# Filling products of the identity at three more places of a two-layer decoder

**Trace summary.** The page is one execution under the profiler, slowest core; times in us unless marked ns, Lnnn a source line. Parts: engine busy times, 40 slices in busy tenths (PEclk is TensorE's granted clock), DMA queues, the critical chain, the costliest instruction groups (busy, mean ns, idle before and its releaser), DMA issues.

```text
span 231.0 us, 3689 instructions; the slowest of 8 cores (228.4 to 231.0 us)
## 1 busy us (share of the span) xinstructions
PE 218.6 (95%) x1473; PEld 191.8 (83%) x1473; DVE 102.8 (44%) x268; ACT 89.6 (39%) x217; POOL 18.2 (8%) x22
## 2 busy tenths in 40 slices
PE   6699998988999999999989999998999999999994
PEld 6696786865898989999788998887889898999883
DVE  3439997885514057857564433664270100000000
ACT  3016896432332652002311626765257222331230
POOL 6000045081000000000500000000000000000000
PEclk9999899989999999999997998999999999898999
DMA  6999999651203694445960186300044479879100
GB/s 119 314 323 335 278 364 335 224 194 78 92 0 91 250 294 143 182 182 189 323 218 3 61 302 220 146 3 0 9 176 182 139 247 356 278 265 294 64 3 20
DMA packets 7297, 42.12 MB, mean 182 GB/s; under 512 B 936, under 2 KB 1536, under 8 KB 2928
## 3 DMA queue, kind: packets, MB, share of 16 engines
q1 hardware_dynamic: 6992, 41.41, 53.2%
q10 hardware_dynamic: 288, 0.48, 0.7%
HBM read 41.77 MB, written 0.11 MB: 181 GB/s over the span
## 4 chain that ended last, share of the span: by engine, by line
PE 77%; DVE 13%; DMA 3%; ACT 2%; POOL 2%; issue 1%; SPq 0%; DVEq 0%
PE bank L172 69%; DMA ring<-w_qk 3%; PE bank L1048 2%; DVE kz L514 2%; PE bank L795 2%; POOL prob L225 2%; DVE xn L455 1%; DVE prob L526 1%; DVE cT L507 1%; DVE split_lo L483 1%; PE bank L767 1%; DVE mx L525 1%; PE bank L175 1%; DVE xn L456 1%; PE bank L174 1%
## 5 line engine op out<-in xcount | busy, mean ns | idle before, releaser
L172 PEld LDWEIGHTS bank<-xT,ring 128*128 128x128 f32 x592 | 72.8, 203 | 3.7 <-DMA ring<-w_qk 2.0
L172 PE MATMUL bank<-xT,ring 128*128 128x112 f32 x592 | 73.6, 287 | 2.1 <-DMA ring<-w_qk 1.7
L172 PE MATMUL bank<-ring,hT 128*112 128x256 f32 x196 | 45.5, 385 | 0.0
L172 PEld LDWEIGHTS bank<-ring,hT 128*112 128x112 f32 x196 | 34.3, 180 | 6.9
L433 ACT ACTIVATE hT<-bank,cb_sb 128x112 f32<-128x112 f32 x64 | 17.2, 361 | 31.7 <-PE bank L172 31.7
L753 DVE SCALAR_TENSOR_TENSOR X<-bank,share,X 112x256 f32<-112x256 f32 x8 | 3.9, 484 | 51.3 <-PE bank L172 51.3
L795 PE MATMUL bank<-ident 128*128 128x128 f32 x92 | 14.4, 319 | 1.6 <-POOL ident L216 1.6
L795 PEld LDWEIGHTS bank<-ident 128*128 128x128 f32 x92 | 13.6, 229 | 1.8 <-POOL ident L216 1.6
L697 DVE CUSTOM_DVE_ANT_0 p<-bank,mask_sb 112x375 f32<-112x375 f32 x16 | 8.7, 546 | 8.1 <-PE bank L172 7.8
L172 PE MATMUL bank<-ring,oT 128*112 128x256 f32 x48 | 11.1, 381 | 0.0
L174 PE MATMUL bank<-split_hi,cTs_hi 128*125 128x512 f32 x24 | 10.7, 446 | 0.2 <-DVE split_lo L483 0.2
(11 more groups left out here) (193 smaller groups left out, 280.6 us busy)
## 6 DMA issues: line engine op xcount, KB each, us to landing
ring<-w_e SPq DMA_DIRECT2D x16, 1024.0 KB, 6.1
ring<-w_gu SPq DMA_DIRECT2D x4, 1024.0 KB, 5.9
ring<-w_f SPq DMA_DIRECT2D x3, 1024.0 KB, 6.3
ring<-w_wq SPq DMA_DIRECT2D x2, 1024.0 KB, 11.8
ring<-w_w SPq DMA_DIRECT2D x2, 1024.0 KB, 16.7
ring<-w_dn SPq DMA_DIRECT2D x4, 512.0 KB, 4.0
ring<-w_qk SPq DMA_DIRECT2D x2, 512.0 KB, 8.3
ring<-w_qk SPq DMA_DIRECT2D x1, 1024.0 KB, 11.7
```

What stands on the lines that cost most here:

```text
L172: return nc.tensor.matmul(o, left, right, start=start, stop=stop)
```

**Old kernel.**

| | us |
|---|---|
| median of 3 runs | 235.36 (234.73 to 235.79) |
| the profiled execution | 232.91 |
| its span, slowest core (6) | 231.0 |
| TensorE busy in that span | 218.6 (95%) |
| VectorE busy | 102.8 (44%) |
| ScalarE busy | 89.6 (39%) |

**Task.**

```python
def _layernorm(x, axis=-1, eps=1e-05):
    m = jnp.mean(x, axis=axis, keepdims=True)
    v = jnp.var(x, axis=axis, keepdims=True)
    return (x - m) / jnp.sqrt(v + eps)
...
x = x + _L0_attn_ref(_layernorm(x), ...)       # 16 heads of 64
x = x + _L0_xattn_ref(_layernorm(x), ctx, ...) # no softmax; q and k scaled to length 1; then an MLP
x = x + _L0_ffn_ref(_layernorm(x), ...)        # 16 routed experts and a shared one
x = x + _L1_attn_ref(_layernorm(x), ...)       # cumulative sum over positions
x = x + _L1_xattn_ref(_layernorm(x), ctx, ...) # softmax attention, gated MLP
x = x + _L1_ffn_ref(_layernorm(x), ...)        # 8 experts
```

**Modification.** It raises the filling products at LN_A from 7 to 8 and those after its transposes from 2 to 5; it puts 9 products ahead of the transposes of LN_B, and 2 products after the transposes of LN_E. The products after LN_A's transposes, at LN_B and after LN_E's transposes write bank 1 and no longer bank 0.

```diff
-        WHILE_NORMED = {LN_A: 7, LN_M: 9, LN_C: 7, LN_D: 7, LN_E: 7, LN_F: 7}
+        WHILE_NORMED = {LN_A: 8, LN_B: 9, LN_M: 9, LN_C: 7, LN_D: 7, LN_E: 7, LN_F: 7}
+        WHILE_LOADED = 5
...
-                def keep_clock(n):
+                def keep_clock(n, bank=0):
                     for _ in range(n):
-                        nc.tensor.matmul(ps[0][:, 0:P], ident[:, :], ident[:, :], start=True, stop=True)
+                        nc.tensor.matmul(ps[bank][:, 0:P], ident[:, :], ident[:, :], start=True, stop=True)
...
                 keep_clock(WHILE_NORMED[LN_A])
                 turn_x(LN_A)
-                keep_clock(2)
+                keep_clock(WHILE_LOADED, 1)
...
                 context(9)
+                keep_clock(WHILE_NORMED[LN_B], 1)
                 turn_x(LN_B)
                 context(10)
...
                 keep_clock(WHILE_NORMED[LN_E])
                 turn_x(LN_E)
+                keep_clock(2, 1)
                 use("wq1")
```

**Outcome.** The edit saved 1.2% of the run time.

The kernel after took 232.38 us (median of 4 runs, 231.97 to 232.58) against 235.19 us for the kernel before (4 runs). The ratio is 0.9877, 95% interval 0.985 to 0.9904: 1.2% or 2.8 us faster.

A forecast was written before the change was run, and what follows sets the result against it. TensorE was taken to bound the kernel, so only its waits and clock could pay. Counting 1.0 us at the first cross attention's norm and nothing elsewhere gave 235.36 - 1.0 = 234.3 us, range 232.7 to 235.7.

The forecast's parts named there:

- I count this place as zero: Second cross attention's norm: two products cost 0.1 us at full clock, 0.5 us at lower, might return 1.7 us; counted zero.
- the added products at the start fit into the wait for the first weights and change nothing: Start of the program: added filling products fit into the wait for the first weights; no gain or loss.
- The step on the first norm: First cross attention's norm: nine products fill the gap, the clock's fall vanishes; 1.4 to 1.7 us saved on half the cores.
- The discount for the maximum: Slowest core decides and falls vary between executions, so only 1.0 of the first norm's 1.7 us is counted.
- The rival: Nine products at low clock take up to 4 us, second place costs 0.5 us: 236.6 us; slower by over 0.5%: 0.13.

**Why the prediction was right on the direction and wrong on the size.**

The main cause of the 2.8 us: filling products take away, or shorten, stretches in which TensorE runs at half rate, at three places. At the start, 23 of 32 profiled cores took over 5 us for their first 32 weight instructions without the added products, and 3 of 48 with them. Behind the first cross attention's norm, 16 of 32 cores lost 1.2 to 1.7 us without the nine products and 0 of 48 with them. Around the second cross attention's norm, 6 of 40 cores stayed at half rate for 6.8 us or more without the two products, and 1 of 40 with them.

On one chip where all was compared the whole change gained 1.9 us; without the two products at the second norm 0.9 us of that was left, without the nine at the first norm 0.9 us, without the added ones at the start 1.4 us. Put in alone, the added products at the start (ratio 0.9992) and the nine at the first norm (1.0001) showed no gain, though their intervals would hide one of up to 1.2 and 0.9 us. The two at the second norm alone gained 0.4%. The 2.8 us were measured on another chip, where the kernel also runs at 0.81 of the clock at times; no run shows what the other 0.9 us is, and the intervals of the two ratios (0.985 to 0.9904 and 0.9884 to 0.9949) overlap.

The prediction was 234.3 us (232.7 to 235.7); 232.38 us was measured, 0.3 us below the range. It had 1.0 us of gain for the first norm and put the two other places at nothing; both of these terms failed.

- **The step "I count this place as zero", for the two products at the second norm, failed.** It set a cost of 0.1 us at full and 0.5 us at half rate against a gain on few cores. The cost is smaller: at full clock the next product starts 0.93 us after the first transpose with the pair and 0.90 us without; on 11 of 40 cores that were still low it was 1.25 us where it is 0.97 us without, so 0.3 us later. The gain is rare per core but not per execution: 6 of 40 cores stayed low for 6.8 us or more without the pair, and in three of the five profiled executions such a core was the slowest; with the pair it was 1 of 40. Of the executions on the two later chips, 33 of 88 without the pair had a core with a mean clock of 0.970 or less, and none of 43 with it. Leaving the pair out of the change cost 1.0 us by the medians. In the mean times that is 0.7 ± 0.9 us, so the size is not clear of noise; with the two longest executions counted in, it is 1.2 ± 1.1 us. That the pair works by filling the 0.39 to 0.48 us of idle time in the low stretch is argued from the windows; what the runs show is that the long stays go with the pair's absence.
- **The step "the added products at the start fit into the wait for the first weights and change nothing" failed.** The wait was read as room without value. That the products fit is right for the kernel after: they end at 6.9 to 8.1 us, and the first weight product starts at 7.4 to 9.1 us with them, where it started at 7.2 to 8.8 us. But five cores of the kernel before came out of that wait at half rate and took 5.45 to 6.92 us for 32 instructions that take 3.83 us at full rate; core 6, the slowest, took 6.46 us, and this stood on its chain of waits as its longest piece of TensorE before 50 us. In the profiled execution of the kernel after no core did; in those of other kernels with the added products 3 of 40 did. Over all profiled executions the part from the first norm of the program to the end of the first cross attention's norm took 47.0 us on cores with a slow start and 45.9 us on the others: 1.1 us, of the 1.6 to 3.1 us that the 32 instructions lose. Part of this goes with weights that came later: among cores whose first weight product started at 8.6 us or later, it was 47.4 us on 14 slow ones and 46.5 us on 12 others. That the rest of the loss goes into later waits for weights is argued, not shown. Leaving these products out of the change cost 0.5 us by the medians, which is within the noise of the slowest core's time; the mean span over all cores rose by 0.7 us, with an interval of 0.3 us to either side.
- **The step on the first norm was right in mechanism and in what a core gains.** Forecast were 1.4 to 1.7 us on half of the cores; measured were 20.3 us to the next norm on all, where 16 of 32 cores without the nine products took 21.5 to 22.0 us (four cores at 0.81 of the clock just ahead took 20.3 to 20.4 us). One size was off: the products were to overshoot the gap of 2.0 us by up to 0.3 us. The gap is 0.77 and 1.54 us, the products take 2.17 us at full clock, and 0.52 us of idle time is left.
- **The discount for the maximum, 1.0 of 1.7 us, came out as a part of the whole.** Left out of the whole change, the nine products are worth 0.9 us; put in alone they showed no gain. In the profiled execution with them alone the slowest core was one with a long stay at the second norm, and six others had a slow start; that such cores then set the end in general is argued from this. The three prices of leaving a part out, 1.0, 0.9 and 0.5 us, add up to 2.4 us where the whole is 1.9 us, within their noise. (235.36 - 1.0 is 234.4, not 234.3.)
- **The rival** (the nine products run at a low clock, take up to 4 us and push the transposes back, and the pair costs 0.5 us: 236.6 us) did not come about. In none of the 48 profiled cores with the nine products was TensorE at half rate there: they took 2.17 us on 44 cores and 2.42 to 2.58 us on four at a clock of 0.81. Its 236.6 us does not follow from its terms either: 2 us and 0.5 us on 235.36 us make 237.9 us.

The Trainium skill, "TensorE: Matmul & The Clock Gate", section "What's actually happening", states that "the default state is throttled, and activity releases the throttle". The trace agrees: in the kernel before, 14 filling instructions took 3.35 us at the very start, and 1.62 us later in the program.

**What to carry to other kernels.**

On several cores read every place where one core does the same instructions more slowly than another, not the slowest core alone: the time is the maximum, and rare losses of single cores, at different places, can make it up together. A wait that no filling shortens can still be worth filling, if what follows runs at half rate behind it. Test the parts of such a change by leaving one out of the whole as well: one part alone may show nothing clear of noise and yet be worth something there. And count how many cores are hit, since eight cores to an execution settle a mechanism sooner than the time of the slowest does.

**What the runs showed of the hardware that was not expected.**

The granted clock in the records can say 1.00 while TensorE runs at half rate near the start of a program. Core 6 of the kernel before, in windows that begin with its first weight products:

```profile
8.00:10.00 2.00, 1.46 (x7) 1.47 (x8) 1.25 (x6) 0.00 (x0) 0.00 (x0) 1.00 1.00 309
10.00:12.00 2.00, 2.00 (x11) 2.00 (x11) 1.38 (x7) 0.30 (x1) 0.00 (x0) 1.00 1.07 344
```

and core 6 of the kernel with 7 and 2 products at the start, where the record shows the fall:

```profile
8.00:10.00 2.00, 1.55 (x7) 1.55 (x8) 1.25 (x6) 0.00 (x0) 0.00 (x0) 0.52 1.02 312
10.00:12.00 2.00, 2.00 (x12) 2.00 (x11) 1.38 (x7) 0.30 (x1) 0.00 (x0) 0.50 1.01 311
```

Both do 11 or 12 instructions in 2 us; core 3 of the kernel before did 21 in the same stretch. So core 6 has the highest mean clock of all cores in the table of the kernel before, 0.971, and the longest span. The duration of equal instructions is the safer reading. The Trainium skill warns of this in "TensorE: Matmul & The Clock Gate", section "Seeing it yourself": such events were observed to be unreliable.

On the first chip both kernels also had stretches at 0.81 of the clock (on core 0 from 21 to 36 us before, from 22 to 37 us after). On the two later chips neither had any in its profiled executions, and the kernel before took 232.32 and 231.70 us there, 2.9 and 3.5 us less than 235.19 us. In the kernel after, cores 4 to 7 had one such stretch more, at 98 to 103 us, and there took 0.6 us more from the fourth to the fifth norm. The Trainium skill, "TensorE: Matmul & The Clock Gate", section "Seeing it yourself", names a limiter that takes a whole die to 13/16 of the clock once three of its cores run dense products, and holds it while the load lasts. The 0.81 fits. The holding does not: on core 0 of the kernel before the clock was back at 1.00 from 36 us on, with TensorE busy for 4.00 of 4.00 us from 32 to 36 us and from 36 to 40 us, and on two chips the same kernel had no such stretch. No run here switched the limiter, so that it was this one is not shown.
